# Linear attention layer: values of a head pair computed one pair later, scores half as wide in part

### What does this kernel compute?

```python
x = x + 0.5 * ffn(layernorm(x))                 # ffn: x @ sign(weight).T
h = layernorm(x)
y = layernorm(h) * ln1_g + ln1_b
Q, K = phi(y @ Wq), phi(y @ Wk); V = y @ Wv      # 16 heads of 64, phi = elu + 1
S, z = cumsum_t(K_t V_t^T), cumsum_t(K_t)        # causal
o = (Q S) / max(Q z, 1e-6)
h = h + o @ Wo
h = h + gelu((layernorm(h) * ln2_g + ln2_b) @ Wf1) @ Wf2
x = x + h
out = x + 0.5 * ffn(layernorm(x))                # x: 8 batches x 512 tokens x 128, float32
```

### What was edited?

Pair p's `earlier_chunks` and `attend` are issued after the scores of pair p+1, and `keys_values` of pair p+1 behind them; the transposes of the output lag by two pairs. For this kT and qT get three buffers, and probs and state two. The last pair of a batch is finished between the first products of the next one (`between_batches`), with three of the eight pairs of the output projection among the V products. In `scores`, for all pairs but the first, the key half that comes later in a chunk multiplies the 64 queries of its own half only and no longer all 128; odd chunks hold their two halves of 64 rows swapped, which the loads and stores (now three DMAs instead of one) and the second layer of the mask provide for. The mask is applied as a minimum against a matrix of zeros and the largest float. The MLP's and the attention's high halves are evicted straight from PSUM. Each weight has its semaphore, and half of the first x is loaded by the other DMA queue.

```diff
+        def token_parts(dram, sbuf, first, last):
+
+            d, s = dram.rearrange("(c p) d -> p c d", p=P), sbuf
+            even, odd = slice(first, last, 2), slice(first + 1, last, 2)
+            return [(d[:, even, :], s[:, even, :]),
+                    (d[0:HEAD, odd, :], s[HEAD:P, odd, :]),
+                    (d[HEAD:P, odd, :], s[0:HEAD, odd, :])]
...
-        kT = sb("kT", [P, 2, T])
-        qT = sb("qT", [P, 2, T])
+        kT = sb("kT", [P, 3, T])
+        qT = sb("qT", [P, 3, T])
...
+        probs = sb("probs", [P, 2, 2, NC, P])
+        state = sb("state", [P, 2, NC - 1, AUG])
...
             sp.dma_start(ffn_w_sb[:], ffn_w).then_inc(ffn_w_loaded, 16)
-            sp.dma_start(w_raw[:, 2, :], Wv).then_inc(w_loaded, 16)
+            for dram, sbuf in X0_PARTS[3:]:
+                sp.dma_start(sbuf, dram).then_inc(x0_loaded, 16)
+            sp.dma_start(w_raw[:, 2, :], Wv).then_inc(w_loaded[0], 16)
+            sp.dma_start(w_raw[:, 1, :], Wk).then_inc(w_loaded[1], 16)
...
+            pool.memset(causal[0:HEAD, 1, HEAD:P], 0.0).then_inc(consts, 1)
+            pool.wait_ge(consts, 3)
+            pool.memset(causal[HEAD:P, 1, 0:HEAD], LARGEST).then_inc(consts, 1)
+            pool.wait_ge(consts, 4)
+            pool.tensor_copy(causal[0:HEAD, 1, 0:HEAD], causal[0:HEAD, 0, 0:HEAD]).then_inc(consts, 1)
+            pool.wait_ge(consts, 5)
+            pool.tensor_copy(causal[HEAD:P, 1, HEAD:P], causal[HEAD:P, 0, HEAD:P]).then_inc(consts, 1)
+            pool.wait_ge(consts, 6)
...
+            def between_batches(b):
+
+                pe.wait_ge(xn_lo_set, b)
+                project_k(b, 0)
+                project_q(b, 0)
+                turn_out(b - 1, NP - 2)
+                earlier_chunks(b - 1, NP - 1)
+                attend(b - 1, NP - 1)
+                project_v(b, 0)
+                project_v(b, 1)
+                turn_k(b, 0)
+                back(turn_at(b) if b < B - 1 else turn_last, "wo_0")
+                project_v(b, 2)
+                project_v(b, 3)
+                turn_out(b - 1, NP - 1)
+                project_k(b, 1)
+                for i in range(4, NC * NV):
+                    project_v(b, i)
+                keys_values(b, 0)
...
+                if b * NP + p > 0:
+                    pe.wait_ge(state_set, (b * NP + p) * (NC - 2))
+                if p >= 3 or (b > 0 and p == 0):
+                    pe.wait_ge(oT_set, b * NP + max(p - 2, 0))
...
-                    t = slice(c * P, (c + 1) * P)
-                    for h in range(2):
+                    for h in ((0, 1), (1, 0))[c % 2]:
+                        t = queries_after(b, p, c, h)
                         s, to = slice(c * P + h * HEAD, c * P + (h + 1) * HEAD), slice(h * HEAD, (h + 1) * HEAD)
                         for e in range(2):
                             r = slice(e * HEAD, (e + 1) * HEAD)
-                            last = pe.matmul(sc[e][to, t], kT[r, p % 2, s], qT[r, p % 2, t], start=True, stop=True)
-                            if c == NC - 1 and h == 1:
+                            last = pe.matmul(sc[e][to, t], kT[r, p % 3, s], qT[r, p % 3, t], start=True, stop=True)
+                            if c == NC - 1 and h == 0:
                                 last.then_inc(scored, 1)
             def earlier_chunks(b, p):
...
+            def queries_after(b, p, c, h):
+
+                later = h == (c + 1) % 2
+                if p > 0 and later:
+                    return slice(c * P + h * HEAD, c * P + (h + 1) * HEAD)
+                return slice(c * P, (c + 1) * P)
...
+                elif name == "wo_0":
+                    out_projection(turn, range(0, 3))
+                elif name == "wo_1":
+                    out_projection(turn, range(3, 5))
+                elif name == "wo_2":
+                    out_projection(turn, range(5, NP))
...
+                elif name == "wf2_0":
+                    mlp_down(turn, range(NC // 2))
+                elif name == "wf2_1":
+                    mlp_down(turn, range(NC // 2, NC))
...
+                if b == 0:
+                    first_products(b)
+                else:
+                    between_batches(b)
                 for p in range(NP):
-                    keys_values(b, p)
-                    if p == 5:
-                        back(turn, "gelu3")
-                    if p + 1 < NP:
-                        project_k(b, p + 1)
-                        project_q(b, p + 1)
-                    if p == 1:
-                        back(turn, "wo_rest")
+
+                    if p == 0:
+                        back(turn, "wo_1")
+                    elif p == 1:
+                        back(turn, "wo_2")
                     elif p == 2:
                         front(turn, "ffn1")
+                    elif p == 4:
+                        back(turn, "gelu1")
+                    elif p == 5:
+                        back(turn, "gelu3")
+                    elif p == 6:
+                        back(turn, "wf2_1")
+                    elif p == 7:
+                        back(turn, "ffn2_T")
+                    if p + 1 < NP:
+                        turn_k(b, p + 1)
+                        project_q(b, p + 1)
+                    if p + 2 < NP:
+                        project_k(b, p + 2)
+                    if p >= 2:
+                        turn_out(b, p - 2)
+                    if p == 1:
+                        front(turn, "ffn1_T")
+                    elif p == 2:
+                        back(turn, "mlp_T")
                     elif p == 3:
-                        back(turn, "mlp_T")
+                        back(turn, "gelu0")
                     elif p == 4:
-                        back(turn, "gelu0")
+                        back(turn, "gelu2")
                     elif p == 5:
-                        back(turn, "wf2")
+                        back(turn, "wf2_0")
                     elif p == 6:
                         front(turn, "xn_T")
                     elif p == 7:
                         back(turn, "ffn2")
+
                     scores(b, p)
-                    earlier_chunks(b, p)
                     if p > 0:
-                        turn_out(b, p - 1)
+                        earlier_chunks(b, p - 1)
+
+                        attend(b, p - 1)
                     if p + 1 < NP:
-                        turn_k(b, p + 1)
-                    if p == 0:
-                        back(turn, "wo_first")
-                    elif p == 1:
-                        front(turn, "ffn1_T")
-                    elif p == 4:
-                        back(turn, "gelu1")
-                    attend(b, p)
-                    if p == 4:
-                        back(turn, "gelu2")
-                    elif p == 6:
-                        back(turn, "ffn2_T")
+                        keys_values(b, p + 1)
...
+                if p == 4:
+                    turn_out(B - 1, NP - 2)
+                    earlier_chunks(B - 1, NP - 1)
+                    attend(B - 1, NP - 1)
...
+                act.wait_ge(mx_filled, turn.mx("mlp_T"))
+                act.activation(u_hi[:], mx[:], ACT.Identity, bias=gb[:, 3:4], scale=gb[:, 2:3]).then_inc(u_hi_set, 1)
+                act.activation(uT[:], mx[:], ACT.Identity, bias=gb[:, 3:4], scale=gb[:, 2:3]) \
+                    .then_inc(mx_drained, 1)
...
-                copy_v(turn)
...
+                else:
+                    exp_k(b, 0)
+                    exp_q(b, 0)
+                    copy_out(b - 1, NP - 2)
+                    copy_v(b, 0)
+                    copy_v(b, 1)
+                    copy_k_rows(b, 0)
+                    copy_v(b, 2)
+                    copy_v(b, 3)
+                    copy_out(b - 1, NP - 1)
+                    exp_k(b, 1)
+                    for i in range(4, NC * NV):
+                        copy_v(b, i)
+                first_state(b, 0)
                 for p in range(NP):
-                    first_state(b, p)
-                    if p == 5 and back:
-                        gelu(turn, 3)
-                    if p + 1 < NP:
-                        exps(b, p + 1)
-                    if p == 3 and back:
-                        mlp_input(turn)
-                    elif p == 4 and back:
-                        gelu(turn, 0)
-                    elif p == 6 and a is not None:
-                        scale_from_mx(turn, "xn_T", xnT, 0)
-                        high_half(turn)
-                    if p > 0:
-                        copy_out(b, p - 1)
+                    if back and p in (4, 5):
+                        gelu(turn, (1, 3)[p - 4])
+                    elif back and p == 7:
+                        copy_from_mx(turn, "ffn2_T", uT)
                     if p + 1 < NP:
                         copy_k_rows(b, p + 1)
+                        exp_q(b, p + 1)
+                    if p >= 2:
+                        copy_out(b, p - 2)
+                    if p + 2 < NP:
```

(250 more changed lines are left out.)

86 lines of the change are left out of this document (36 added, 50 removed).

### Where does the old version spend its time?

One profiled execution on the slowest core, in us unless ns is written; L12 is line 12 of the kernel. 1 busy time (PEld: TensorE's weight loads), 2 busy tenths in 40 slices (PEclk: granted clock), 3 DMA queues, 4 the chain that ended last, 5 costly groups with the idle time before them and its releaser, 6 DMA issues.

```text
span 579.4 us, 19339 instructions
## 1 busy us (share of the span) xinstructions
PE 544.9 (94%) x8557; PEld 466.8 (81%) x8557; DVE 371.5 (64%) x1053; ACT 314.5 (54%) x619; POOL 78.8 (14%) x125
## 2 busy tenths in 40 slices
PE   2799999999999999999999999999999999999976
PEld 1588889887897879878898878978788788988865
DVE  3679755956578654967559574695648773484832
ACT  3565564755547653674726646475544756366322
POOL 2403000300013000310004000030002200010021
PEclk9999999999999999999999999999999999999987
DMA  6000000001000010000100010000100000000000
GB/s 204 18 3 3 6 16 2 3 1 38 3 2 2 2 38 2 3 1 3 38 2 2 1 39 2 3 2 2 38 1 3 2 2 21 2 2 2 21 0 19
DMA packets 11427, 8.12 MB, mean 14 GB/s; under 512 B 976, under 2 KB 10832, under 8 KB 11344
## 3 DMA queue, kind: packets, MB, share of 16 engines
q1 hardware_dynamic: 7104, 4.79, 2.8%
q10 hardware_dynamic: 4240, 2.10, 1.2%
HBM read 4.79 MB, written 2.10 MB: 12 GB/s over the span
## 4 chain that ended last, share of the span: by engine, by line
PE 83%; ACT 7%; DVE 6%; DMA 1%; issue 1%; SPq 1%; POOL 0%; POOLq 0%; DVEq 0%
PE avs L527 11%; PE sc L500 10%; PE pr_k L408 10%; PE mx L377 9%; PE pr_q L408 7%; PE ks L461 5%; PE sc L408 4%; PE mx L399 4%; PE avs L408 4%; PE ks L482 3%; PE avs L517 3%; PE pr_k L468 3%; PE mx L357 3%; PE mx L364 2%; DVE probs L905 2%; PE mx L388 2%
## 5 line engine op out<-in xcount | busy, mean ns | idle before, releaser
L905 DVE TENSOR_TENSOR probs<-sc,causal 128x512 f32<-128x512 f32 x128 | 82.4, 685 | 12.5 <-PE sc L500 11.7
L889 DVE SCALAR_TENSOR_TENSOR kT<-e_k,r_k 128x512 f32<-128x512 f32 x64 | 46.6, 729 | 65.8 <-ACT r_k L726 65.6
L763 ACT ACTIVATE oT<-ks 128x512 f32<-128x512 f32 x63 | 37.8, 600 | 87.4 <-PE ks L461 87.4
L527 PEld LDWEIGHTS avs<-v_aug,probs 128*64 128x64 f32 x2048 | 65.5, 137 | 12.0 <-issue 9.4
L527 PE MATMUL avs<-v_aug,probs 128*64 128x65 f32 x2048 | 74.5, 225 | 0.1
L500 PE MATMUL sc<-qT,kT 64*64 64x128 f32 x2048 | 70.7, 275 | 0.0
L500 PEld LDWEIGHTS sc<-qT,kT 64*64 64x64 f32 x2048 | 55.2, 132 | 13.4 <-issue 10.0
L725 ACT ACTIVATE e_k<-pr_k 128x512 f32<-128x512 f32 x64 | 38.3, 598 | 33.1 <-PE pr_k L408 32.4
L377 PE MATMUL mx<-wo_sb,oT 128*128 128x128 f32 x448 | 52.3, 275 | 0.0
L377 PEld LDWEIGHTS mx<-wo_sb,oT 128*128 128x128 f32 x448 | 51.7, 192 | 0.6
L889 DVE SCALAR_TENSOR_TENSOR qT<-e_q,r_q 128x512 f32<-128x512 f32 x64 | 43.8, 685 | 6.3 <-ACT r_q L731 6.3
(11 more groups left out here) (180 smaller groups left out, 1053.3 us busy)
## 6 DMA issues: line engine op xcount, KB each, us to landing
x_in<-in_L_attn_x ACTq DMA_DIRECT2D x7, 256.0 KB, 2.9
out<-x SPq DMA_DIRECT2D x7, 256.0 KB, 2.3
w_raw<-in_L_attn_Wv SPq DMA_DIRECT2D x1, 512.0 KB, 3.9
w_raw<-in_L_attn_Wk SPq DMA_DIRECT2D x1, 512.0 KB, 5.5
w_raw<-in_L_attn_Wq SPq DMA_DIRECT2D x1, 512.0 KB, 6.4
wo_sb<-in_L_attn_Wo SPq DMA_DIRECT2D x1, 512.0 KB, 7.4
x_in<-in_L_attn_x ACTq DMA_DIRECT2D x2, 128.0 KB, 3.5
geluT<-in_L_attn_Wf SPq DMA_DIRECT2D x1, 256.0 KB, 7.7
```

The source lines that it names most:

```text
L527: last = pe.matmul(av_rows[r, e, c, 0:HEAD + 1], probs[:, e, c, r], v_aug[:, c, p, e, 0:HEAD + 1], start=False, stop=(c == NC - 1), skip_g ...
L889: dve.scalar_tensor_tensor(to[:, p % 2, :], e[:], 1.0, r[:], ALU.min, ALU.add).then_inc(phi_set, 1)
L905: dve.tensor_tensor(probs[:, e, :, :], sc[e][:].rearrange("p (n t) -> p n t", t=P), causal[:].unsqueeze(1).to_broadcast([P, NC, P]), ALU.m ...
```

### How long did it take before?

| | |
|---|---|
| median of 3 runs | 581.48 us (579.05 to 582.04) |
| the profiled execution | 581.1 us, span 579.4 us |
| granted TensorE clock, mean | 0.99 |
| TensorE matmul busy | 544.9 us, 94% |
| VectorE busy | 371.5 us, 64% |
| ScalarE busy | 314.5 us, 54% |
| GpSimd busy | 78.8 us, 14% |

### What was expected?

The prediction took TensorE, 94% busy, to bound the kernel. Narrower scores 11, fewer tile-shape changes 14, waits 7 and head 2, less 6 for table loads, made 28 us gained: 553 us, range 541 to 568.

### Did it help?

The edit cost 6.5% of the run time.

| | before | after |
|---|---|---|
| median | 580.85 us (579.05 to 582.04, 4 runs) | 618.41 us (615.79 to 622.31, 4 runs) |
| ratio to before | | 1.0655, 95% interval 1.0586 to 1.0724 |
| the profiled execution | 581.1 us, span 579.4 us | 616.88 us, span 615.1 us |
| granted TensorE clock, mean | 0.99 | 0.969 |
| one batch of the loop | 68.4 us | 73.4 us |

A forecast was written before the change was run, and what follows sets the result against it.

The forecast's parts named there:

- TensorE's own sequence bounds the kernel: TensorE, busy 94% of the span, bounds the kernel; nearly all gain must come from its sequence, one batch taking 68.4 us.
- the term of the waits: TensorE waits 5.3 us for normalised rows and 4.0 us for GELU's eviction; longer distances should remove most, 7 us.
- The rival of the prediction: VectorE's states ahead of the mask stall TensorE 0.6 us a pair, giving back 38 us: 590 us; slower by over 0.5%: 0.04.
- Narrower scores: Half of the score matmuls at 64 columns: a pair's group takes 0.67 us, not 0.86; 11 us gained over 56 pairs.
- Fewer changes of tile shape: Before attend and keys times values: one 0.11 us change a pair on TensorE instead of three; 14 us gained over 64 pairs.
- Table loads: GELU and exp alternate more often on ScalarE, two more table loads a batch, GELU's results gating `mx`: 6 us lost.
- The head: At the kernel's start, a semaphore for each weight may give 2 us.

### Why was the prediction wrong?

The main cause of the measured slowdown (580.9 to 618.4 us) is one new stall a batch: TensorE waits 4.2 us at the start of pair 7 for the normalised rows of the last FFN, which VectorE makes last in a line of five operations, and then runs for some 4 to 6 us at the low clock. With these rows made earlier on VectorE and nothing else changed, the kernel took 590.2 us, 28.3 us less. With the stall filled by 16 matmuls without use it took 605.8 us, which puts the clock's share at about 12.6 us and that of the stall itself at 15.7. On the clock, a granted 0.50 (1.2 GHz) follows the stall and 1.00 stands where the filler keeps the engine at work. The Trainium skill, "TensorE: Matmul & The Clock Gate", Part 1, says that the clock is gated by activity between these two levels; the traces agree.

Point by point:

- That TensorE's own sequence bounds the kernel: right for the kernel before. The step that failed is the term of the waits, "longer distances should remove most, 7 us" of the waits for normalised rows and for GELU. The lag lengthens the distances of scores, mask and attend, but the pieces of front and back, which hang between them on VectorE's list, got shorter ones. The residual of the MLP moved from pair 5 to pair 6, and its normalisation stayed behind the mask of pair 6, with TensorE wanting it at once at the start of pair 7. The wait for rows went from 5.3 to 28.7 us and that for GELU from 4.0 to 8.8, where both together should have fallen by 7. Removing the one long stall does not save the term: with the rows early TensorE still waits 3.64 us in a batch against 1.53 before, and the kernel is 9.2 us slower than before.
- The rival of the prediction, the states ahead of the mask and 0.6 us of stall in each pair, 590 us: wrong in its place and in its evenness. The loss is in one pair of eight, and the rows wait behind the states and the mask. VectorE's order was indeed the danger.
- Narrower scores, 11 us: right on the engine, 1.4 us a batch, 0.2 us in each of seven pairs. There was some luck in it: the 0.67 us taken for a pair's group is what 32 loads at 21 ns take, but only half of the matmuls became narrow, and 16 at 27 ns and 16 at 21 ns make 0.77 us. In time it was 4.8 us (with the rows early, 594.98 us with scores over 128 queries against 590.16 us), since 0.6 of the 1.4 us a batch is waited out again; the rest of the difference, outside the loop's whole batches, was not traced to a cause.
- Fewer changes of tile shape (the part of TensorE's array that a matmul fills), 14 us: failed. It was counted too high: three changes a pair were supposed before, but in five pairs of eight keys times values stood right behind attend, in the same 128x64 shape and 0.05 us after it, so there were two. And it left out what is lost in exchange. Per batch, attend gains 0.3 us and the transposes 1.3 us, but the projections of K and Q lose 1.25 us, since K and Q are now projected apart, each behind another kind of work, and K also behind the copy of the key rows out of the same PSUM bank (0.27 to 0.45 us from Q's last pass to K's first, in place of 0.23). With wide scores, the sum of all work is 66.68 us against 66.84 before: about 1 us in the kernel. The Trainium skill, "TensorEngine Tiling (Array Packing)", Key Properties, says that a change of tiling mode drains TensorE; the 0.1 us per change in the traces (0.33 us to the first 64x64 matmul behind a full-size pass, in place of 0.23) agree with it. The prediction counted only such changes, but one from transposes to the projections' passes costs nearly as much (0.32 us for the first pass, in place of 0.23).
- Table loads, 6 us given back: right. With relu for GELU (the output is another) the lagging kernel with early rows gained 10.5 us and the kernel before 4.5 us. The Trainium skill, "ScalarE: Activation LUTs", What ACT_TABLE_LOAD costs, gives 1283 ns for a load; the traces agree with 1,283 ns.
- The head, 2 us: half right. The first V product starts at 15.4 us in place of 18.9, but that of batch 1 comes later than before, at 74.25 us in the changed kernel and 75.77 with the rows early, against 72.00. About 1.5 us of this is order, as K and Q of batch 1 now stand ahead of it (with the rows early, 72.09 to 73.58 us). The rest is lost within batch 0. One wait there is for the first keys, 1.29 us in the changed kernel and 2.25 us with the rows early, where the low clock follows it; the share of each was not tried.
- Still open: with the stall and all table loads of GELU out of both, the lagging order takes 579.7 us and the old one 576.0. The loop's whole batches are not the reason: 67.53 us each against 67.70, so that the shorter work pays there for the waits that remain. The loss lies outside the six batches measured, 173.0 us against 166.5 in the profiled runs (of which that of the old order was its fastest), that is in the first batch, the last one and the tail. Which step there costs it was not tried.

### What carries over to other kernels?

When a tuned order is shifted by one step, follow each small chain that rides in the same queues (here the normalisation of one FFN) from its producer to its consumer: here the worst new wait, not the average distance, set the time. An engine that is 94% busy has little to win from a new order, but loses a stall in full, and if the stall lets TensorE's clock fall, a good part again (12.6 us of clock beside 15.7 us of stall in this kernel). Count what a new grouping separates (K from Q) as well as what it joins.

### What did the runs show of the hardware that was not expected?

- A stall of 4.2 us was followed by about 6 us at 1.2 GHz in one batch and about 4 us in the next (granted clock 0.58 and 0.57 from 358 to 362 us); 112 matmuls whose result nobody reads, put into the stalls, made the kernel 12.6 us faster.
- In batch 0 of the kernel with early rows TensorE was busy for 2.40 us between 20 and 25 us, with one wait of 2.25 us, and the granted clock was 0.57 from 25 to 29 us. In the changed kernel the same wait was 1.29 us, and the clock stayed at 1.00.
- A first projection pass behind transposes holds TensorE for 0.32 us, one behind another pass for 0.23 us.
